# New instruction orders on every engine of an adaLN attention and FP4 FFN block

**Profiler page.** How to read it: one execution, slowest core, us unless ns; L and a number is a source line. 1 busy time by engine, 2 the same in 40 slices (tenths; PEclk the granted TensorE clock), 3 DMA queues, 4 the chain that set the end, 5 groups by cost and what they waited for, 6 DMA issues and landing times.

```text
span 122.2 us, 2296 instructions; the slowest of 8 cores (116.7 to 122.2 us)
## 1 busy us (share of the span) xinstructions
PE 94.4 (77%) x613; PEld 62.0 (51%) x613; DVE 100.8 (82%) x260; ACT 77.3 (63%) x297; POOL 63.9 (52%) x98
## 2 busy tenths in 40 slices
PE   3959996985098995799996759999959677772761
PEld 3945863752084553577554545454525426532751
DVE  5999889996068765968899999879999999978931
ACT  3411899999049797597998999939993132241030
POOL 6608593414012042373938238729369788699410
PEclk9999999555555599555799995999999999999999
DMA  2792015329912058917349600000000100000111
GB/s 59 152 258 85 0 64 193 94 58 202 295 50 86 3 49 197 237 52 235 99 100 254 159 8 3 0 0 0 5 0 0 46 0 3 0 0 0 48 43 43
DMA packets 9337, 9.72 MB, mean 80 GB/s; under 512 B 870, under 2 KB 8680, under 8 KB 9324
## 3 DMA queue, kind: packets, MB, share of 16 engines
q1 hardware_dynamic: 9036, 9.43, 29.4%
q10 hardware_dynamic: 288, 0.13, 0.4%
HBM read 5.89 MB, written 3.68 MB: 78 GB/s over the span
## 4 chain that ended last, share of the span: by engine, by line
DMA 28%; DVE 23%; PE 18%; issue 11%; POOL 9%; SPq 5%; ACT 3%; DVEq 0%; POOLq 0%; ACTq 0%
DMA k_stack<-split_dram 11%; DMA split_dram<-kv_lo 7%; DVE neg_max L852 6%; DMA mod_bc<-mod_dram 5%; PE bank L1271 5%; PE score_ps L1221 5%; DMA x_in<-x 4%; PE score_ps L1175 2%; ACT probs L676 2%; SPq L286 2%; PE bank L1241 2%; DVE hid_am L818 2%; POOL hid_q L400 1%; PE score_ps L1344 1%; POOL h_q L375 1%
## 5 line engine op out<-in xcount | busy, mean ns | idle before, releaser
L676 ACT ACTIVATE probs<-score_ps,neg_max 128x256 f32<-128x256 f32 x128 | 59.1, 490 | 7.2 <-DVE neg_max L852 6.8
L852 DVE TENSOR_REDUCE neg_max<-score_ps 128x2 f32<-128x512 f32 x64 | 42.3, 678 | 9.7 <-PE score_ps L1221 9.4
L1221 PE MATMUL score_ps<-v_stack,k_stack 128*128 128x256 f32 x96 | 25.2, 381 | 6.9 <-DMA k_stack<-split_dram 6.4
L676 ACT ACTIVATION_READ_ACCUMULATOR probs<-score_ps,neg_max 128x1 f32 x128 | 28.5, 222 | 0.0
L1221 PEld LDWEIGHTS score_ps<-v_stack,k_stack 128*128 128x128 f32 x96 | 17.6, 240 | 17.9 <-ACT probs L676 10.7
L1271 PE MATMUL bank<-probs,q_z 128*32 128x256 f32 x256 | 19.4, 416 | 1.3 <-DVE q_z L933 0.7
L1271 PEld LDWEIGHTS bank<-probs,q_z 128*32 128x32 f32 x256 | 6.8, 116 | 7.6 <-DVE q_z L933 1.5
L515 POOL TENSOR_TENSOR rstd<-var,minus_half 128x2 f32<-128x2 f32 x4 | 2.8, 704 | 12.7 <-DVE var L864 12.7
L711 ACT ACTIVATE hid_T<-bank 118x384 f32<-118x384 f32 x6 | 2.9, 490 | 9.5 <-PE bank L1332 9.5
L1221 PE MATMUL score_ps<-first_kv 32*128 32x256 f32 x32 | 7.6, 377 | 1.7 <-ACT probs L676 1.5
L535 POOL TENSOR_TENSOR q_z<-q_T,inv_sum 128x128 f32<-128x128 f32 x6 | 2.5, 443 | 9.9 <-DVE inv_sum L921 9.9
(11 more groups left out here) (148 smaller groups left out, 195.5 us busy)
## 6 DMA issues: line engine op xcount, KB each, us to landing
split_dram<-kv_hi SPq DMA_DIRECT2D x6, 256.0 KB, 3.0
split_dram<-kv_lo SPq DMA_DIRECT2D x6, 256.0 KB, 3.4
v_stack<-split_dram SPq DMA_DIRECT2D x3, 512.0 KB, 4.9
k_stack<-split_dram SPq DMA_DIRECT2D x12, 128.0 KB, 6.1
mod_bc<-mod_dram SPq DMA_DIRECT2D x4, 256.0 KB, 7.1
x_in<-x SPq DMA_DIRECT2D x4, 128.0 KB, 4.8
out<-out_t SPq DMA_DIRECT2D x4, 128.0 KB, 1.7
w_ff<-w_ffn SPq DMA_DIRECT2D x2, 192.0 KB, 5.1
```

Of the source, the lines that this page charges most:

```text
L676: after(nc.scalar.activation(probs[p][:, h, a, :], score_ps[:, j % 4, a, :], ACT.Exp, bias=neg_max[:, p, n:n + 1], accum_out=row_sum[:, p, ...
L852: after(nc.vector.tensor_reduce(neg_max[:, b % 2, 2 * j:2 * j + 2 * heads], score_ps[:, banks, :, :].rearrange("p b a n -> p (b a) n"), AX ...
L1221: done = after(nc.tensor.matmul(score_ps[:, j % 4, a, :], k_rows, v_rows, start=True, stop=True), exped, 2 * (n - 3), first=n > 3 and a == 0)
```

**Timings so far.**

| what | value |
|---|---|
| time, median of 3 runs | 124.07 us (122.81 to 125.64) |
| the profiled execution: its own time / span of its slowest core | 123.75 us / 122.2 us |
| spans of the eight cores | 116.7 to 122.2 us |
| mean granted TensorE clock of the cores | 0.860 to 0.912 |
| busy share: TensorE / VectorE / ScalarE / GpSimd | 77% / 82% / 63% / 52% |

**Computes.**

```python
mod = (_silu(L0_c) @ L0_wmod).reshape(32, 6, 1, -1)
sa, ca, ga, sb, cb, gb = (mod[:, i] for i in range(6))
ga = (2 * (ga >= 0) - 1) * jnp.maximum(jnp.abs(ga), 0.25)      # gb likewise
h = _layernorm(x, axis=-1) * (1 + ca) + sa                      # x: 32 x 256 x 128
# attention, 16 heads of 8 rows
q = (h @ Wq + bq).reshape(b, 16, 8, t)                          # k, v likewise
attn = softmax(jnp.einsum('bhdt,bhds->bhts', k, v) * temperature)
x = x + ga * jnp.einsum('bhdt,bhts->bhds', q, attn).reshape(b, t, d)
h = _layernorm(x, axis=-1) * (1 + cb) + sb
# FP4 in blocks of 16 of both operands of each product, inner size 352
gate = fp4_linear(h, w_gate);  y = fp4_linear(h, w_up)
x = x + gb * fp4_linear(_silu(gate) * y, w_down)
```

**Change tried.** Only the order lists change: the same instructions, sizes, buffers and waits are issued in another order on each queue. The core of it, around the first scores, the store and load of the stacks, and the modulation rows:

```diff
 SyncE (DMA queue)
-load_x(0); load_bias(); load_w_qkv(); load_x(1); load_ff(0); load_x(2); load_gates_w(); load_ff(1)
-load_ff(2); load_x(3); store_split(1, 0, 0); store_split(1, 1, 0); store_split(1, 0, 1)
+load_x(0); load_w_qkv(); load_x(1); load_x(2); load_bias(); load_ff(0); load_gates_w(); load_x(3)
+load_ff(1); load_ff(2); store_split(1, 0, 0); store_split(1, 1, 0); store_split(1, 0, 1)
...
-store_split(2, 0, 0); store_split(2, 1, 0); store_split(2, 0, 1); store_split(2, 1, 1); store_mod()
-load_mod(0); load_v_stack(2)
-for n in range(4):
+store_split(2, 0, 0); store_split(2, 1, 0); store_mod(); load_mod(0); store_split(2, 0, 1)
+store_split(2, 1, 1); load_v_stack(2)
+for n in range(3):
     load_k_stack(2, n)
-load_mod(1); store_split(3, 0, 0); store_split(3, 1, 0); store_split(3, 0, 1); store_split(3, 1, 1)
-load_v_stack(3); load_k_stack(3, 0); load_k_stack(3, 1); load_mod(2); load_k_stack(3, 2); load_mod(3)
-load_k_stack(3, 3)
+load_mod(1); load_k_stack(2, 3); store_split(3, 0, 0); store_split(3, 1, 0); store_split(3, 0, 1)
+load_mod(2); store_split(3, 1, 1); load_v_stack(3)
+for n in range(3):
+    load_k_stack(3, n)
+load_mod(3); load_k_stack(3, 3)
...
 VectorE
-zero_bias(); zero_select(0); selection(0, 0); stats1_rows(0); selection(0, 1); variance1(0)
-zero_select(1); normalise1(0); condition_silu(); selection(1, 0); stats1_rows(1); shift_and_scale()
-biases(); ff_max(0); ff_scale(0); selection(1, 1); stats1_rows(2); variance1(1); v_hi(0); k_hi(0)
-v_lo(0); k_lo(0); gates(); stack_out(1); variance1(2); max_one(0, 0); ff_recip(0); max_one(0, 1)
-max_one(0, 2); stats1_rows(3); k_hi(1); max_one(0, 3); v_hi(1); max_one(0, 4); v_lo(1); max_one(0, 5)
-k_lo(1); max_one(0, 6); ff_y(0); max_one(0, 7); ff_max(1); ff_exponent(0)
-for n in range(8, 11):
+zero_select(0); selection(0, 0); zero_select(1); selection(0, 1); stats1_rows(0); variance1(0)
+zero_bias(); stats1_rows(1); selection(1, 0); selection(1, 1); condition_silu(); normalise1(0)
+stats1_rows(2); shift_and_scale(); biases(); variance1(1); ff_max(0); v_hi(0); k_hi(0); v_lo(0); k_lo(0)
+ff_max(1); gates(); stack_out(1); ff_scale(0); variance1(2)
+for n in range(3):
     max_one(0, n)
-gates_floor(); ff_max(2); ff_magic(0); k_hi(2); max_one(0, 11); ff_recip(1); max_one(0, 12); ff_add(0)
-max_one(0, 13); max_one(0, 14); k_lo(2); max_one(0, 15); v_hi(2); max_one(1, 0); max_one(1, 1)
-row_sums_inv(0); ff_y(1); max_one(1, 2); v_lo(2); max_one(1, 3); ff_exponent(1); max_one(1, 4)
-ff_magic(1); max_one(1, 5); gates_signed()
+ff_recip(0); k_hi(1); v_hi(1); k_lo(1); v_lo(1); ff_recip(1); max_one(0, 3); max_one(0, 4); ff_y(0)
+max_one(0, 5); ff_y(1)
...
+ff_max(2); ff_exponent(0); k_lo(2); max_one(0, 13); ff_magic(0); max_one(0, 14); gates_floor()
+gates_signed(); max_one(0, 15); ff_add(0); max_one(1, 0); v_lo(2); max_one(1, 1); row_sums_inv(0)
...
 TensorE
-scores(0, 0); x_transpose(1); scores(0, 1); scores(0, 2); first_stacks(3); kv_proj(1); scores(0, 3)
-scores(0, 4); q_proj(1)
+x_transpose(1)
+for n in range(3):
+    scores(0, n)
+kv_proj(1); first_stacks(3); q_proj(1); scores(0, 3); x_transpose(2); scores(0, 4); scores(0, 5)
+kv_proj(2)
...
-scores(1, 10); scores(1, 11); mix(0, 6); scores(1, 12); mix(0, 7); scores(1, 13); scores(1, 14)
-x_transpose(3); scores(1, 15); kv_proj(3); scores(2, 0); ff_transpose(1); scores(2, 1); scores(2, 2)
+mix(0, 2); mix(0, 3); scores(1, 8); mix(0, 4); mix(0, 5); scores(1, 9); mix(0, 6); mix(0, 7)
+scores(1, 10); scores(1, 11); x_transpose(3); scores(1, 12); ff_transpose(0); scores(1, 13)
+scores(1, 14); kv_proj(3); scores(1, 15); scores(2, 0); scores(2, 1); ff_transpose(1); scores(2, 2)
...
-up_proj(2, 0); up_proj(2, 1); hid_transpose(1, 0); keep_warm(8); hid_transpose(1, 1); down_proj(1, 0)
-down_proj(1, 1); h2_transpose(3); gate_proj(3, 0); gate_proj(3, 1); hid_transpose(2, 0); up_proj(3, 0)
-up_proj(3, 1); hid_transpose(2, 1); down_proj(2, 0); down_proj(2, 1); keep_warm(10); hid_transpose(3, 0)
+hid_transpose(0, 1); down_proj(0, 0); down_proj(0, 1); h2_transpose(2); gate_proj(2, 0); keep_warm(8)
+gate_proj(2, 1); up_proj(2, 0); up_proj(2, 1); hid_transpose(1, 0); hid_transpose(1, 1); down_proj(1, 0)
+down_proj(1, 1); h2_transpose(3); gate_proj(3, 0); gate_proj(3, 1); up_proj(3, 0); up_proj(3, 1)
+hid_transpose(2, 0); hid_transpose(2, 1); keep_warm(10); down_proj(2, 0); down_proj(2, 1)
```

More of the change, by code:

```diff
@@ L606, in ff_rescale @@
                 ff_rescale_on(pool, nc.gpsimd, i)
-            zero_k(1, 0); zero_q(); rstd1_pow(0); rstd1_pow(1); zero_k(1, 1); normalise1(1); rstd1_pow(2)
-            zero_k(1, 2); zero_k(1, 3); normalise1(2)
-            for n in range(3):
-                zero_k(0, n)
-            ff_scale(1); zero_k(0, 3); ff_sub(0); ff_rescale(0); q_scaled(0); rstd1_pow(3); normalise1(3); ff_y(2)
-            ff_sub(1); rstd2_pow(0); ff_rescale(1); normalise2(0); q_scaled(1); scale2(0); shift2(0); ff_add(2)
@@ L615, in _ @@
[L615 to L623, removed]
+            rstd1_pow(0); rstd1_pow(1); zero_q(); normalise1(1); rstd1_pow(2); ff_scale(1); zero_k(1, 0)
@@ new lines, in _ @@
+            normalise1(2)
+            for n in range(1, 4):
+                zero_k(1, n)
+            for n in range(4):
+                zero_k(0, n)
+            q_scaled(0); ff_y(2); rstd1_pow(3); ff_sub(0); normalise1(3); ff_sub(1); ff_rescale(0); ff_add(2)
+            rstd2_pow(0); ff_rescale(1); normalise2(0); scale2(0); shift2(0); q_scaled(1); ff_sub(2); h2_scale(0)
+            h2_y(0); h2_sub(0); residual1(1); h2_rescale(0); gate_down_weights(0); rstd2_pow(1); h2_scale(1)
+            h2_y(1); hid_scale_half(0, 0); h2_add(1); h2_sub(1); q_scaled(2); hid_y_half(0, 0); gate_down_weights(1)
@@ new lines, in _ @@
+            hid_scale_half(0, 1); hid_y_half(0, 1); h2_rescale(1); hid_add_half(0, 0); residual1(2)
+            hid_sub_half(0, 0); rstd2_pow(2); hid_sub_half(0, 1); hid_rescale_half(0, 0); h2_scale(2)
+            hid_rescale_half(0, 1); h2_y(2); hid_scale_half(1, 0); h2_add(2); hid_y_half(1, 0); h2_sub(2)
+            h2_rescale(2); hid_y_half(1, 1); rstd2_pow(3); hid_add_half(1, 1); hid_sub_half(1, 0); h2_y(3)
+            hid_rescale_half(1, 0); hid_rescale_half(1, 1); hid_scale_half(2, 0); h2_add(3); gate_down_weights(2)
@@ L624, in _ @@
+            h2_rescale(3); hid_y_half(2, 1); hid_add_half(2, 1); hid_rescale_half(2, 0); hid_sub_half(2, 1)
+            hid_scale_half(3, 0); hid_rescale_half(2, 1); hid_y_half(3, 0); gate_down_weights(3); hid_add_half(3, 0)
             hid_sub_half(3, 1)
@@ L713, in hidT_out @@
                     .then_inc(hidT_made[a], 1)
-            load_w_mod(); load_columns(); condition_tanh(); biases(); h_out(0); q_out(0); stack_out(0); stack_out(2)
-            h_out(1); exps(0, 0); stack_out(3)
-            for n in range(1, 7):
+            load_w_mod(); load_columns(); condition_tanh(); biases(); h_out(0); stack_out(0); stack_out(2); h_out(1)
+            q_out(0); exps(0, 0); exps(0, 1); stack_out(3); q_out(1); exps(0, 2); h_out(2)
+            for n in range(3, 16):
                 exps(0, n)
-            h_out(2); exps(0, 7); exps(0, 8); q_out(1)
@@ L721, in _ @@
-            for n in range(9, 16):
-                exps(0, n)
-            for n in range(11):
+            for n in range(5):
                 exps(1, n)
-            ff_out(0); exps(1, 11); h_out(3); exps(1, 12); q_out(2)
-            for n in range(13, 16):
+            q_out(2)
+            for n in range(5, 11):
                 exps(1, n)
-            exps(2, 0); exps(2, 1); q_out(3)
-            for n in range(2, 6):
+            h_out(3); exps(1, 11); ff_out(0)
+            for n in range(12, 16):
+                exps(1, n)
@@ L730, in _ @@
+            exps(2, 0); q_out(3); exps(2, 1); exps(2, 2); ff_out(1)
+            for n in range(3, 6):
                 exps(2, n)
-            ff_out(1)
+            ff_out(2)
             for n in range(6, 9):
                 exps(2, n)
-            ff_out(2); exps(2, 9); h2T_out(0); exps(2, 10); exps(2, 11); tanh(0, 0)
+            h2T_out(0); exps(2, 9); exps(2, 10); tanh(0, 0)
+            for n in range(11, 16):
+                exps(2, n)
+            tanh(0, 1)
+            for n in range(9):
+                exps(3, n)
@@ L735, in _ @@
+            h2T_out(1); exps(3, 9); exps(3, 10); tanh(1, 0); exps(3, 11); tanh(1, 1)
             for n in range(12, 16):
-                exps(2, n)
-            exps(3, 0); tanh(0, 1)
-            for n in range(1, 7):
                 exps(3, n)
[L740 to L746, removed]
@@ L747, in _ @@
-            hidT_out(1, 1); h2T_out(3); tanh(3, 0); hidT_out(2, 0); tanh(3, 1); hidT_out(2, 1); hidT_out(3, 0)
+            hidT_out(0, 0); hidT_out(0, 1); h2T_out(2); tanh(2, 0); tanh(2, 1); hidT_out(1, 0); open_tables()
+            hidT_out(1, 1); h2T_out(3); tanh(3, 0); tanh(3, 1); hidT_out(2, 0); hidT_out(2, 1); hidT_out(3, 0)
             hidT_out(3, 1)
@@ L1103, in _ @@
-            for n in range(6, 10):
-                max_one(1, n)
```

(117 more changed lines are left out.)

**Predicted.** Bound by k and v's two DRAM round trips, between them by nearly full VectorE and ScalarE; 2.0 + 1.6 = 3.6 us at most, about 0.6 lost in the tail: 124.1 - 3.0 = 121.1 us, range 117.5 to 125.0.

**After the run.** Faster: a run takes 4.6% less time than it did.

The changed kernel took 118.08 us (median of 4 runs, 117.11 to 119.21) beside 123.79 us for the kernel before (4 runs): ratio 0.9538, 95% interval 0.9423 to 0.9652, so 4.6% faster, 5.7 us. The forecast had been 121.1 us, 3.0 us of gain. In some executions of any of these kernels the cores of one die run longer at a lower granted clock, and the ratios leave those out. The profiled execution took 117.11 us; its cores span 112.7 to 115.5 us (116.7 to 122.2 before), and their mean granted TensorE clock is 0.936 where it was 0.879.

The account below looks back on a forecast made before the run.

Parts of the forecast that it names:

- The gap ahead of batch 1: Batch 1's scores stand 4.8 us for `k_stack`; low parts made three maxima earlier win about 2 us.
- the late bias load: At the start, bias loaded fifth instead of second; with second `stats`, could delay batch 0 by over 1 us.
- The early broadcast: Batch 0's gate broadcast there by about 41 us, so batch 3's k and v start 3 to 4 us earlier.
- the 1.9 us: Transpose for batch 3 waiting for batch 0's `gated`; counted inside the second wait's path and not added.
- the two waits: Batch 1's scores waiting for `k_stack`, and batch 0's `gated` path to batch 3's stack; 3.6 us at most.
- The wait for batch 3's stack: Batch 3's stack should land before its scores ask for it, freeing a 1.6 us wait.
- The tail: Behind 71 us VectorE is at 9 tenths and more, so about 0.6 us is lost again in the FFN.
- The clock: TensorE at half clock in another stretch while scores limit, with batch 0 delayed: about 126.8 us; slower 0.11.
- its two terms: 2.0 us from batch 1's earlier low parts and 1.6 us from batch 3's stack landing in time.

**Why the forecast had the right direction and too small a gain.**

**The gap ahead of batch 1: right.** The forecast was 2 us from making batch 1's low parts three maxima earlier. The mean gap between the exponentials of batches 0 and 1 went from 3.2 to 1.1 us, 2.1 us. With the new opening alone, the new orders up to batch 1's low parts of k and v, the kernel took 121.98 us for 124.47, ratio 0.984. The forecast also feared that the late bias load costs the start. ScalarE did wait for the bias, 1.1 us on the slowest core where it had not waited before, and the first exponential came 0.4 us later in the mean; that the one makes the other was not tested.

**The early broadcast: right direction, wrong account. This is the step that failed.** The forecast held that finishing the gates early and sending their broadcast ahead of two stores would make batch 3's k and v earlier, that this pays only where batch 3's scores wait for their stack, and that the 1.9 us in which TensorE's transpose waited for `gated` was inside that path and not to be added. But each engine runs its queue in order. ScalarE's read of that transpose out of its PSUM bank, `hT` of batch 3, stands between batch 1's exponentials, and ScalarE waited for it at once. Core 5 of the kernel before, 30 to 56 us (us in total, times, longest us):

```profile
ACT hT L687 <- PE bank L1231: 2.0, 1, 2.0
```

The stop was 1.6 us in the mean of the cores, and none in the changed kernel, long before any stack was asked for. The Trainium skill (Perfetto Trace Analysis, "Tensor Engine Instruction (MATMUL, LD_WEIGHTS)") calls ScalarE, VectorE and GpSimd strict FIFO; the trace agrees, as no exponential passes the waiting `hT`.

The forecast also took VectorE and ScalarE to be nearly full from 34 us on, so that little but the two waits could be won. The page before does not say so: VectorE's digits between 34 and 55 us are 5 to 9. Here are 16 us on the slowest core before and after (length, busy us of PE, PEld, DVE, ACT and POOL with counts, granted clock, DMA share, GB/s):

```profile
34.00:50.00 16.00, 13.66 (x100) 8.38 (x101) 11.64 (x27) 11.80 (x49) 3.68 (x7) 0.71 0.40 88
```

```profile
34.00:50.00 16.00, 14.00 (x116) 9.03 (x116) 15.20 (x37) 16.00 (x69) 10.09 (x16) 0.96 0.52 143
```

ScalarE had 4.2 us free there, 1.4 us of it ahead of batch 1's first exponential, and none after. What each part of the change does to batch 1 (means over the eight cores, the last line over cores 4 to 7 alone; "idle" is ScalarE's idle time within the stage):

| kernel | exponentials of batch 1, us | idle before `hT` | idle before exponentials | granted clock within batch 1 |
|---|---|---|---|---|
| before | 18.5 | 1.6 | 0.8 | 0.78 |
| with the gates and their broadcast early | 17.5 | 0.2 | 1.2 | 0.79 |
| with the new opening | 18.1 | 1.4 | 0.7 | 0.81 |
| with both | 16.5 | 0.1 | 0.5 | 0.84 |
| changed | 16.1 | 0.0 | 0.3 | 0.92 |
| changed, the gates and their broadcast put back | 19.4 | 0.0 | 3.5 | 0.85 |

In the last of these the broadcast held VectorE for 4.2 us on core 7, and ScalarE stood 4.2 us before an exponential. The granted clock does not carry this stage: at 0.84 and 0.85 it takes 16.5 and 19.4 us, and at 0.78 and 0.79 it takes 18.5 and 17.5 us. The early gates and broadcast alone gave 0.9 of the 2.4 us, and a ratio of 0.988 (0.976 to 0.9992) for the whole; together with the new opening they gave 1.9.

**The wait for batch 3's stack: wrong sign.** The forecast counted 1.6 us, from one core, as freed. In the kernel before, ScalarE had no gap between the exponentials of batches 2 and 3 in the mean of the cores, so there was nothing to free: only three cores' TensorE waited for that stack after 60 us, and ScalarE was busy while the slowest one's waited. In the changed kernel the gap is 0.9 us. Two things make it. Batch 3's low parts came about 6 us earlier (54.2 to 48.3 us in the median core), but the last load of the stack was issued only 2.2 us earlier (62.2 to 60.0 us), largely because the change puts the broadcast of batch 2 between the two low stores, and the store behind it then took 5.8 us until the next load could be issued, where it had taken 3.2 us. And the exponentials of batch 2 now start 4.7 us earlier and so ask for the next stack earlier. The two microseconds around that broadcast, core 7 of the changed kernel (same columns):

```profile
50.00:52.00 2.00, 1.37 (x18) 0.88 (x20) 1.76 (x4) 2.00 (x10) 2.00 (x4) 1.00 1.03 282
```

The 16 DMA engines are full there (share 1.03). The Trainium skill (DMA: Bandwidth & Descriptors, "Issuing engines are not separate DMA queues") says that transfers started by the scalar, sync or gpsimd engine run on the same 16 DMA engines and interleave. With the broadcasts of batches 2 and 3 moved behind the last load of batch 3's stack, the wait behind the store was 3.1 us, the gap fell to 0.2 us on all cores, and the ratio to before was 0.947 (0.941 to 0.954) beside 0.954 (0.942 to 0.965), so a gain of the whole is not separated.

**The tail: wrong sign, size not settled.** The forecast let 0.6 us be lost in the FFN behind the last exponential; 1.1 us was won there in the mean. The new tail order behind the old head won nothing (ratio 1.005). On the three cores of the kernel before whose clock fell to half in the tail it took 29.7 us, and 28.8 us on the others; in the changed kernel all eight took 28.0 us at full clock. So some 0.3 us of the mean goes with the clock. The other 0.8 us comes at full clock, but it is not the tail's order alone.

**The clock: a share of the gain that the forecast named only as a danger.** The mean clock rose from 0.879 to 0.936. In one kernel, with the same order on both cores, batch 2's exponentials took 17.1 us on a core at full clock and 19.2 us on one that was at half clock for the first 6.9 us of them. The time is that of the slowest core, and the old order had the larger spread: its slowest core's span was 2.0 us above the mean of the eight (122.2 and 120.2 us), the new order's 0.9 us (115.5 and 114.5 us). No run changed the clock alone.

**The main cause.** The change took two stops out of ScalarE's row of exponentials: 2.1 us ahead of batch 1 (its stack's round trip begins earlier) and 2.4 us within batch 1 (1.6 us of it the stop behind batch 0's gate). The opening and the early gates and broadcast alone, in the old kernel, gave a ratio of 0.9707 (0.9632 to 0.9783), 2.9 of the 4.6 per cent, at a clock of 0.892. The remaining 1.7 per cent, about 2 us, lies in the order of the middle and the tail and in the steadier clock. How it splits between these stays open. That the forecast's range held the measured time owes something to luck: one of its two terms came as said, the other had the wrong sign, and a stop that it had set aside made up for it.

**What to carry to other kernels.**

When a wait is shown on one engine, look at what the other engines have behind it in their queues: a wait of 1.9 us on TensorE was also a stop of 2.0 us on the engine that sets the pace, and it cost time there, not where its data were used last. Read a gap on all cores before counting on it; the slowest core's wait for the stack was not there on five of the other seven. A broadcast issued just ahead of a store on which a round trip hangs can delay that round trip by more than its own issue: 2.6 us in the mean here, for an issue of 0.5 us.

**What the runs showed of the hardware that was not expected.**

The same instructions in the same order took 17.1 us on one core and 19.2 us on another, for the 32 exponentials of batch 2 in a kernel that has the new orders only behind the last scores. ScalarE paces that stage, and its own exponentials were no slower on the slower core (474 ns each in the mean, 493 ns on the faster). What differs is the granted clock: over the first 6.9 us TensorE did 35 products at 0.52 (nearly all of it 1.2 GHz) and 68 at 1.00 (2.4 GHz), and ScalarE idled more often. The clock had fallen just after TensorE stood 2.3 us for batch 2's stack, and the late landing itself cost that core 1.1 us; whether the one led to the other was not tested. In the kernel before the same stage took 19.2 us on the core with a mean clock of 0.82 in it, and 17.1 and 17.5 us on the two at 1.00.
